# GpSimd signals the inverted blocks and their flipped copy with two semaphores instead of one, and the copies out and back are ordered anew

## The chip, the core and the metric

The kernel runs on one core of a Trainium2 chip. The metric is the device time of one execution in microseconds (us), from the first to the last instruction on any engine. The engines named below are PE (TensorE, matrix multiply), DVE (VectorE), ACT (ScalarE), POOL (GpSimd) and SP (SyncE, which here only waits and issues DMA transfers).

## What is computed

Two transformer-like layers on x of shape (8, 1024, 256), in float32. The first layer has a feed-forward block, a gated delta-rule attention over 16 heads (a recurrence over time with a 64 by 128 state per head), and the feed-forward block again; the second layer has two channel-mix blocks around a block-local softmax attention. The part that matters here is the recurrence:

```
def step(S, inp):
    q_t, k_t, v_t, a_t, b_t = inp
    kS = jnp.einsum('bhd,bhdv->bhv', k_t, S)
    kkS = jnp.einsum('bhd,bhv->bhdv', k_t, kS)
    S = a_t[..., None, None] * (S - b_t[..., None, None] * kkS) + jnp.einsum('bhd,bhv->bhdv', k_t, v_t)
    o_t = jnp.einsum('bhdv,bhd->bhv', S, q_t)
    return (S, o_t)
```

The kernel doesn't run it step by step. It takes 64 steps as a chunk; inside a chunk the corrections form a triangular system of 64 by 64 per head, and the kernel inverts its matrix once, so that a chunk is a handful of matmuls.

## The kernel before

Time is cut into 16 groups of 512 steps (8 sequences, two groups each). A group has 8 chunks of 64 steps and 8 pairs of heads, so 128 triangular matrices of 64 by 64, held for two heads at once on 128 partitions in the tile AT. Each is inverted as four 32 by 32 blocks: the two diagonal blocks by forward substitution on POOL, the block between them from these by two small matmuls on PE.

POOL wants one matrix on each partition, so SP carries the blocks through memory outside the core, in two halves of four chunks each. All these transfers are issued by SP, one after another, in `inverse_traffic`:

1. `gather(half)`: four DMAs write the diagonal blocks of AT to `cells_in`, in pieces of 32 floats (L411). One DMA loads them as the tile M, one block per partition, 128 by 1024 (L432, L436).
2. POOL substitutes in M (`substitute`, L1168 and L1171), using the tile TMP for products. `finish_cells` then sets the diagonal to 1 (L1175) and copies M with each block's rows and columns exchanged into TMP (L1177): the flipped copy.
3. `spill()`: SP writes M to `cells_out` (L418) and TMP to `cells_nat` (L419), 512 KB each.
4. `scatter(half)`: four DMAs bring the inverted blocks back from `cells_out` to the diagonals of AT (L426), two more bring half of the flipped copies from `cells_nat` to the tile ND (L428), again in pieces of 32 floats.

PE waits for all six DMAs at once (the semaphore `d_back` reaches 96, L2088 and L2089 for the first half, L2129 and L2130 for the second). Then `inverse_q` multiplies with the blocks in ND, ACT copies the result to QP, `inverse_t` multiplies with the blocks in AT, and ACT copies that into AT. These are matmuls of 32 by 32.

Around this, each engine runs a list written by hand: the end of the previous group (feed-forward and attention of the second layer, called the tail) is spread in slices, `fill(n)`, between the steps of the recurrence. PE does seven slices, waits for `d_back`, does `inverse_q`, one slice, `inverse_t`, one slice, then `keys_t(0)` and the eight chunks. A slice on PE there is one pair of gate and up matmuls (WG, WU). In program names, M, TMP, AT, ND and QP are all parts of the tile BIG.

Of the kernel before, what the change touches and what calls it, by code (L numbers as in the profile page):

```python
# [82 lines left out]
def bass_macaron(nc, x_in, w_gate, w_up, w_down, wq, wk, wv, wab, a_log, dt_bias, wo, conv_w,  # L83
                 w_qk, w_va, w_out, w_r, w_k, w_v, mu, consts, out):
    ctx = ExitStack()
    with ctx:
# [3 lines left out]
        def sem(name):  # L90


            return ctx.enter_context(nc.semaphore(name))


        def v3(ap, a):
            return ap.rearrange("p (a b) -> p a b", a=a)
# [90 lines left out]
        M, TMP = WO[:, 0:1024], WO[:, 1024:2048]  # L188
# [90 lines left out]
        m_loaded = sem("m_loaded")  # L279
        sub_done = sem("sub_done")  # L280
        spilled = sem("spilled")
        d_back = sem("d_back")
        nd_free = sem("nd_free")
        qp_ps = sem("qp_ps")
# [72 lines left out]
        cells_nat = nc.dram_tensor("cells_nat", (P, SUB * SUB), F32).ap()  # L357

        def cell_rows(scratch):

            return scratch.rearrange("(m e b) (j i) -> e b j m i", e=2, b=2, j=SUB)

        def diagonal(half, e, b):

            lo = C * e + SUB * b
            rows = AT[lo:lo + SUB, half * CELLS * C:(half + 1) * CELLS * C]
            return v3(rows, CELLS)[:, :, SUB * b:SUB * b + SUB]
# [9 lines left out]
        @block.sync  # L377
        def _(sp):
            for dst, src, _w in ints:
                sp.dma_start(dst, src).then_inc(loaded, 16)  # L380
            for dst, src in plain:
                sp.dma_start(dst[:, :], src).then_inc(loaded, 16)
            sp.dma_start(NEGA[:, :], a_log.rearrange("(o h) -> o h", o=1).broadcast_to([P, H])).then_inc(loaded, 16)
            sp.dma_start(DTB[:, :], dt_bias.rearrange("(o h) -> o h", o=1).broadcast_to([P, H])).then_inc(loaded, 16)
            def load(row):
                sp.dma_start(v3(R, NT), x_in[bass.ds(row, G), :].rearrange("(t p) d -> p t d", p=P)).then_inc(x_loaded, 16)

            def store(row, p):
                for k in range(2):
                    sp.wait_ge(x_final, 1)  # L390
                    sp.sem_inc(x_final, -1)
                    sp.dma_start(out[bass.ds(row + k * 2 * P, 2 * P), :].rearrange("(t p) d -> p t d", p=P),
                                 v3(XS[p][:, 2 * D * k:2 * D * k + 2 * D], 2)).then_inc(stored, 16)
                sp.wait_ge(stored, 32)
                sp.sem_inc(stored, -32)

            def load_qk():
                for dst, src in ((WQ, wq), (WK, wk)):
                    sp.dma_start(dst, src).then_inc(qkv_back, 16)

            def load_v():
                sp.wait_ge(x_used, 1)
                sp.sem_inc(x_used, -1)
                sp.dma_start(WV[:, :], wv).then_inc(wv_back, 16)

            def gather(half):
                sp.wait_ge(at_ready, HALF)
                sp.sem_inc(at_ready, -HALF)
                for e in range(2):
                    for b in range(2):  # L410
                        sp.dma_start(cell_rows(cells_in[half])[e, b], diagonal(half, e, b)).then_inc(gathered, 16)  # L411
                sp.wait_ge(gathered, 64)
                sp.sem_inc(gathered, -64)

            def spill():
                sp.wait_ge(sub_done, 1)
                sp.sem_inc(sub_done, -1)
                sp.dma_start(cells_out, M).then_inc(spilled, 16)  # L418
                sp.dma_start(cells_nat, TMP).then_inc(spilled, 16)  # L419
                sp.wait_ge(spilled, 32)  # L420
                sp.sem_inc(spilled, -32)

            def scatter(half):
                for e in range(2):
                    for b in range(2):
                        sp.dma_start(diagonal(half, e, b), cell_rows(cells_out)[e, b]).then_inc(d_back, 16)  # L426
                for e in range(2):
                    sp.dma_start(v3(ND[C * e:C * e + SUB, :], CELLS), cell_rows(cells_nat)[e, 0]).then_inc(d_back, 16)  # L428

            def inverse_traffic():  # L430
                gather(0)
                sp.dma_start(M, cells_in[0]).then_inc(m_loaded, 16)  # L432
                gather(1)
                spill()
                scatter(0)
                sp.dma_start(M, cells_in[1]).then_inc(m_loaded, 16)  # L436
                spill()
                sp.wait_ge(nd_free, 1)
                sp.sem_inc(nd_free, -1)
                scatter(1)  # L440
                sp.wait_ge(a_done, 1)
                sp.sem_inc(a_done, -1)
                sp.dma_start(WO[:, :], wo).then_inc(wo_back, 16)

            def next_x(row):
                sp.wait_ge(r_free, 1)
                sp.sem_inc(r_free, -1)
                load(row)

            def next_qk():  # L450
                sp.wait_ge(chunks_done, 1)
                sp.sem_inc(chunks_done, -1)
                load_qk()

            sp.wait_ge(w_cleared, 1)
            load(0)
            load_qk()
            sp.sem_inc(xs_free, 1)
            load_v()
            inverse_traffic()  # L460
            next_x(G)
            sp.wait_ge(x_final, 2)
            sp.sem_inc(x_final, -2)
            sp.sem_inc(xs_free, 1)
            next_qk()
            with sp.Fori(0, B * GROUPS // 2 - 1) as n:
                for p in range(2):
                    load_v()
                    inverse_traffic()
                    next_x(n * (2 * G) + (p + 2) * G)  # L470
                    store(n * (2 * G) + p * G, p)
                    sp.sem_inc(xs_free, 1)
                    next_qk()
            load_v()
            inverse_traffic()
            next_x(0)
            store((B * GROUPS - 2) * G, 0)
            sp.wait_ge(chunks_done, 1)
            sp.sem_inc(chunks_done, -1)
            store((B * GROUPS - 1) * G, 1)  # L480
# [570 lines left out]
        def _(pool):  # L1051
# [121 lines left out]

            def finish_cells():
                q.memset(M[:, 0:SUB * SUB:SUB + 1], 1.0)  # L1175
                pool.drain()
                q.tensor_copy(v3(TMP, SUB), M.rearrange("p (j i) -> p i j", j=SUB))  # L1177
                pool.drain().then_inc(sub_done, 1)

            def prepare():  # L1180

# [36 lines left out]
            def recurrence():  # L1218
# [6 lines left out]
                for k in range(FILL_FIRST):  # L1225
                    fill(1)
                    if k < 5:
                        substitute(21 + 2 * k, 23 + 2 * k)
                    if k == 4:
                        finish_cells()  # L1230
                pool.wait_ge(m_loaded, 16)
                pool.sem_inc(m_loaded, -16)  # L1232
                for c in range(CHUNKS + 1):
                    fill(FILL[c][0])
                    if c < 2:
                        substitute(1 + 15 * c, 8 + 15 * c)
                    if c == CHUNKS:
                        rstd(0)
                        rstd(1)
                    if c >= 1:  # L1240
                        pool.wait_ge(ms_ready, 1)
                        pool.sem_inc(ms_ready, -1)  # L1242
                        q.tensor_tensor(out=FR[:, :], in0=MS[:, :], in1=NHALF[:, :], op=ALU.pow).then_inc(fr_ready, 1)  # L1243
                    fill(FILL[c][1])
                    if c < 2:
                        substitute(8 + 15 * c, 16 + 15 * c)
                    if c == 1:
                        finish_cells()
                    fill(FILL[c][2])
# [1051 lines left out]
```

## Time and profile before

| | |
|---|---|
| median of 3 runs | 7472.01 us (7466.28 to 7480.6) |
| the profiled execution | 7487.58 us, of which its span is 7484.5 us |
| busy share of the span | PE 85%, DVE 61%, ACT 35%, POOL 30% |
| mean granted clock of PE | 0.917 of full speed |

Busy shares are averages over the 16 groups and over stages with different limits; the waits of the engine that is nearly always busy, PE, say more. The granted clock is 1.00 at 2.4 GHz and 0.50 at 1.2 GHz; means between these are stretches with both.

### The profile page before, as it was taken

Reading aid. Unit: us, or ns where it says so; the run is one execution under the profiler, and the core shown is the slowest. Engines: PE = TensorE matmul, PEld = TensorE weight load, DVE = VectorE, ACT = ScalarE, POOL = GpSimd, SP = SyncE. Lnnn points to the kernel's source line nnn. Section 1 sums busy time; section 2 is a strip of 40 time slices with the busy share of each in tenths; the row PEclk is TensorE's granted clock in tenths of the full one; section 3 lists DMA queues with packets and bytes.
Section 4 is the critical chain, followed back from the end, with each engine's and each line's share of the span. In section 5 each row is a group of like instructions: output and inputs, shape, how many; then the busy total and the mean of one; then the engine's idle time right before and its main releaser. Section 6 shows DMA issues by size and latency. Waiting matters only on the chain. (4 is left out here: it accounts for less than half of the span.)

```text
span 7484.5 us, 162627 instructions
## 1 busy us (share of the span) xinstructions
PE 6325.5 (85%) x60192; PEld 4574.5 (61%) x60192; DVE 4573.0 (61%) x9685; ACT 2618.9 (35%) x5275; POOL 2267.8 (30%) x3893
## 2 busy tenths in 40 slices
PE   7888888988889888888888888788888888888887
PEld 4665746656566665656657566565755657566575
DVE  6556675665756657565566656657556575655664
ACT  3334242332424325243242423324233252432421
POOL 2513224151331514215133241423315133151321
PEclk9899998999989999898988989899899998999998
DMA  1110001011010110001100010110101010011100
GB/s 53 33 38 22 27 31 38 29 28 34 21 36 29 32 41 22 23 29 32 41 22 27 31 36 31 22 40 21 35 29 32 30 33 23 29 32 41 22 27 5
DMA packets 376536, 226.37 MB, mean 30 GB/s; under 512 B 336896, under 2 KB 353920, under 8 KB 367488
## 3 DMA queue, kind: packets, MB, share of 16 engines
q1 hardware_dynamic: 375680, 215.29, 9.9%
q8 instruction: 496, 8.13, 0.4%
q14 instruction: 360, 2.95, 0.1%
HBM read 156.54 MB, written 58.72 MB: 29 GB/s over the span
## 5 line engine op out<-in xcount | busy, mean ns | idle before, releaser
L1580 PE MATMUL PS<-BIG 64*64 64x128 f32 (+3 forms) x23200 | 1094.5, 260 | 235.9 <-PEq L2026 105.5
L827 DVE SCALAR_TENSOR_TENSOR PS<-BIG,CW,PS 128x512 f32<-128x512 f32 x1536 | 1155.8, 753 | 215.6 <-DVEq L825 137.3
L1580 PEld LDWEIGHTS PS<-BIG 64*64 64x64 f32 (+2 forms) x23200 | 933.1, 138 | 379.9 <-issue 368.6
L1580 PE MATMUL PS<-XT,BIG 128*128 128x512 f32 x2048 | 1068.4, 655 | 50.1 <-PEq L1891 50.1
L1583 PE MATMUL PS<-CST,BIG 128*128 128x128 f32 x3536 | 558.5, 296 | 312.8 <-PEq L1658 82.8
L1583 PEld LDWEIGHTS PS<-CST,BIG 128*128 128x128 f32 x3536 | 415.8, 149 | 434.6 <-issue 417.8
L1243 POOL TENSOR_TENSOR FR<-MS,NHALF 128x8 f32<-128x8 f32 x128 | 209.9, 1640 | 1485.2 <-POOLq L1242 1303.7
L1580 PEld LDWEIGHTS PS<-XT,BIG 128*128 128x128 f32 x2048 | 400.7, 207 | 399.5 <-issue 390.3
L1089 POOL TENSOR_TENSOR RSTD<-VAR,NHALF 128x2 f32<-128x2 f32 x202 | 142.3, 704 | 1602.0 <-POOLq L1088 1595.3
L1580 PE MATMUL PS<-BIG,CST 128*128 128x256 f32 (+1 forms) x1360 | 507.8, 519 | 112.1 <-PEq L1961 98.9
L1171 POOL TENSOR_TENSOR BIG<-BIG 128x30 f32<-128x30 f32 (+14 forms) x960 | 499.9, 521 | 136.4
L1168 POOL TENSOR_TENSOR BIG<-BIG 128x30 f32<-128x30 f32 (+14 forms) x960 | 474.5, 494 | 184.4 <-POOLq L1232 52.9
L1580 PE MATMUL PS<-XT,WG 128*128 128x256 f32 (+1 forms) x1200 | 444.3, 497 | 45.2 <-PEq L1652 20.7
L1580 PE MATMUL PS<-BIG,VO 128*128 128x256 f32 x2080 | 467.1, 382 | 0.9 <-PEq L2210 0.9
L1580 PEld LDWEIGHTS PS<-BIG,CST 128*128 128x128 f32 x1360 | 266.0, 207 | 330.1 <-issue 304.3
L1580 PEld LDWEIGHTS PS<-CST,BIG 64*64 64x64 f32 (+1 forms) x4224 | 329.8, 165 | 187.8 <-issue 185.2
L1580 PEld LDWEIGHTS PS<-BIG,VO 128*128 128x128 f32 x2080 | 393.5, 190 | 66.0 <-issue 14.3
L1580 PE MATMUL PS<-XT,WU 128*128 128x256 f32 (+1 forms) x1200 | 413.8, 469 | 0.0
L958 DVE TENSOR_REDUCE MS<-BIG 128x4 f32<-128x512 f32 x256 | 174.1, 685 | 373.7 <-DVEq L957 373.6
L1415 ACT ACTIVATE BIG<-PS 128x512 f32<-128x512 f32 x512 | 304.2, 594 | 204.1 <-ACTq L1414 204.0
L1580 PE MATMUL PS<-WD,BIG 128*128 128x256 f32 x1584 | 352.5, 381 | 21.6 <-PEq L1626 18.3
L1580 PE MATMUL PS<-CST,BIG 64*64 64x64 f32 (+1 forms) x4224 | 334.1, 235 | 29.1 <-PEq L1858 20.4
(152 smaller groups left out, 10194.1 us busy)
## 6 DMA issues: line engine op xcount, KB each, us to landing
BIG<-in_wv SPq DMA_DIRECT2D x16, 2048.0 KB, 7.4
BIG<-in_wo SPq DMA_DIRECT2D x16, 2048.0 KB, 8.7
BIG<-in_wq SPq DMA_DIRECT2D x16, 1024.0 KB, 4.9
BIG<-in_wk SPq DMA_DIRECT2D x16, 1024.0 KB, 7.6
cells_in<-BIG SPq DMA_DIRECT2D x128, 128.0 KB, 2.7
BIG<-cells_in SPq DMA_DIRECT2D x32, 512.0 KB, 3.7
cells_out<-BIG SPq DMA_DIRECT2D x32, 512.0 KB, 2.6
cells_nat<-BIG SPq DMA_DIRECT2D x32, 512.0 KB, 3.6
```

The lines of the kernel that those rows point to most:

```text
L827: op = v.scalar_tensor_tensor(y, pre[:, j:j + G], CW[:, i * TAPS + j:i * TAPS + j + 1], y, ALU.mult, ALU.add)
L958: v.tensor_reduce(MS[:, 4 * x:4 * x + 4], v3(SQO[c][:, 512 * x:512 * x + 512], 4), AX, ALU.add)
L1089: q.tensor_tensor(out=RSTD[:, 2 * k:2 * k + 2], in0=VAR[:, 2 * k:2 * k + 2], in1=NHALF[:, 0:2], op=ALU.pow).then_inc(rstd_ready, 1)
L1168: q.tensor_tensor(out=tmp, in0=each(cells[:, 0:j, j], j, w), in1=over(cells[:, j, j + 1:SUB], j, w), op=ALU.mult)
L1171: q.tensor_tensor(out=cells[:, 0:j, j + 1:SUB], in0=cells[:, 0:j, j + 1:SUB], in1=tmp, op=ALU.add)
L1243: q.tensor_tensor(out=FR[:, :], in0=MS[:, :], in1=NHALF[:, :], op=ALU.pow).then_inc(fr_ready, 1)
L1415: a.activation(TH[:, (i % 2) * G:(i % 2) * G + G], conv_bank(i), ACT.Tanh, scale=0.5).then_inc(cth_ready, 1)
L1580: return nc.tensor.matmul(out_, l, r, start=start, stop=stop)
L1583: return nc.tensor.matmul(out_, in_, ident, is_transpose=True, start=True, stop=True)
```

## The change

In `finish_cells` POOL signals `sub_done` when the diagonal is set, ahead of the flipped copy, and a new semaphore `flip_done` after it. SP issues the write of M at the first signal and the write of TMP at the second. The four DMAs of the blocks then wait for the write of M alone, and the two of the flipped copies for a second new semaphore, `flip_spilled`, behind them in SP's order. PE's wait for all six stays.

```
             def spill():
                 sp.wait_ge(sub_done, 1)
                 sp.sem_inc(sub_done, -1)
                 sp.dma_start(cells_out, M).then_inc(spilled, 16)
-                sp.dma_start(cells_nat, TMP).then_inc(spilled, 16)
-                sp.wait_ge(spilled, 32)
-                sp.sem_inc(spilled, -32)
+                sp.wait_ge(flip_done, 1)
+                sp.sem_inc(flip_done, -1)
+                sp.dma_start(cells_nat, TMP).then_inc(flip_spilled, 16)
+                sp.wait_ge(spilled, 16)
+                sp.sem_inc(spilled, -16)
 
             def scatter(half):
                 for e in range(2):
                     for b in range(2):
                         sp.dma_start(diagonal(half, e, b), cell_rows(cells_out)[e, b]).then_inc(d_back, 16)
+                sp.wait_ge(flip_spilled, 16)
+                sp.sem_inc(flip_spilled, -16)
                 for e in range(2):
                     sp.dma_start(v3(ND[C * e:C * e + SUB, :], CELLS), cell_rows(cells_nat)[e, 0]).then_inc(d_back, 16)
...
             def finish_cells():
                 q.memset(M[:, 0:SUB * SUB:SUB + 1], 1.0)
-                pool.drain()
+                pool.drain().then_inc(sub_done, 1)
                 q.tensor_copy(v3(TMP, SUB), M.rearrange("p (j i) -> p i j", j=SUB))
-                pool.drain().then_inc(sub_done, 1)
+                pool.drain().then_inc(flip_done, 1)
```

SP's list before, from the second gather of a group to the reload of M; in brackets the semaphores that an issue waits for.

```order
L411 DMA cells_in<-BIG 32x32x32 [waits at_ready]
L411 DMA cells_in<-BIG 32x32x32 x3
L418 DMA cells_out<-BIG 128x1024 [waits gathered,sub_done]
L419 DMA cells_nat<-BIG 128x1024
L426 DMA BIG<-cells_out 32x32x32 [waits spilled]
L426 DMA BIG<-cells_out 32x32x32 x3
L428 DMA BIG<-cells_nat 32x32x32 x2
L436 DMA BIG<-cells_in 128x1024
```

The same stretch of SP's list in the changed kernel, whose lines stand two to six further down.

```order
L413 DMA cells_in<-BIG 32x32x32 [waits at_ready]
L413 DMA cells_in<-BIG 32x32x32 x3
L420 DMA cells_out<-BIG 128x1024 [waits gathered,sub_done]
L423 DMA cells_nat<-BIG 128x1024 [waits flip_done]
L430 DMA BIG<-cells_out 32x32x32 [waits spilled]
L430 DMA BIG<-cells_out 32x32x32 x3
L434 DMA BIG<-cells_nat 32x32x32 [waits flip_spilled]
L434 DMA BIG<-cells_nat 32x32x32
L442 DMA BIG<-cells_in 128x1024
```

No DMA has changed its place in the list. What moved is the waits: the write of TMP has one of its own, and the wait for that write stands behind the four DMAs of the blocks instead of ahead of them.

## Rows read from the trace of the kernel before

**Rows 1.** PE's waits over the whole span: us in total, times, longest.

```profile
PE PS L1580 <- PEq L2089: 56.1, 16, 5.6
PE PS L1580 <- PEq L2130: 31.5, 16, 2.0
```

**Rows 2.** SP in order of time: start, us of issuing, line, transfer, count.

```profile
248.83 0.34 SPq L418 DMA_DIRECT2D cells_out<-BIG  x1
249.21 0.43 SPq L419 DMA_DIRECT2D cells_nat<-BIG  x1
252.85 2.31 SPq L426 DMA_DIRECT2D BIG<-cells_out  x4
255.20 1.27 SPq L428 DMA_DIRECT2D BIG<-cells_nat  x2
256.52 0.92 SPq L436 DMA_DIRECT2D BIG<-cells_in  x1
...
336.38 1.23 SPq L428 DMA_DIRECT2D BIG<-cells_nat  x2
...
677.27 2.59 SPq L411 DMA_DIRECT2D cells_in<-BIG  x4
```

**Rows 3.** POOL in order of time; in brackets the idle time before and its releaser.

```profile
246.69 1.99 POOL L1177 COPY BIG<-BIG 128x1024 f32<-128x1024 f32 x1
...
291.15 0.71 POOL L1089 TENSOR_TENSOR RSTD<-VAR,NHALF 128x2 f32<-128x2 f32 x1 [23.08 <-POOLq L1088]
...
675.12 0.62 POOL L1168 TENSOR_TENSOR BIG<-BIG 128x240 f32<-128x240 f32 x1
...
677.50 0.62 POOL L1168 TENSOR_TENSOR BIG<-BIG 128x240 f32<-128x240 f32 x1 [0.93 <-POOLq L1207]
```

**Rows 4.** Stretches: busy us of PE, PEld, DVE, ACT, POOL, granted clock, DMA share, GB/s.

```profile
249.60:252.30 2.70, 2.62 (x12) 2.37 (x13) 0.00 (x0) 0.38 (x1) 0.00 (x0) 1.00 0.97 388
252.30:253.70 1.40, 1.40 (x8) 1.22 (x8) 0.00 (x0) 0.00 (x0) 0.00 (x0) 1.00 0.00 0
253.70:258.40 4.70, 3.12 (x15) 2.40 (x13) 2.84 (x9) 0.38 (x1) 0.71 (x1) 1.00 1.11 171
...
259.90:263.50 3.60, 3.57 (x129) 3.54 (x129) 0.00 (x0) 1.18 (x2) 1.74 (x6) 0.51 0.07 25
263.50:266.70 3.20, 3.20 (x9) 2.48 (x8) 0.00 (x0) 1.18 (x2) 2.46 (x6) 0.50 0.03 8
266.70:269.50 2.80, 2.80 (x132) 2.40 (x131) 0.84 (x2) 1.50 (x3) 1.09 (x3) 0.98 0.01 3
...
355.50:358.50 3.00, 3.00 (x28) 2.54 (x24) 0.00 (x0) 1.89 (x5) 0.00 (x0) 0.51 0.00 0
...
2980.70:2997.30 16.60, 14.27 (x235) 11.59 (x235) 1.31 (x4) 5.48 (x10) 5.30 (x14) 0.50 0.01 3
```

**Rows 5.** PE's matmuls in order of time, idle time before and releaser in brackets.

```profile
259.93 3.60 PE L1580 MATMUL PS<-BIG 32*32 32x32 f32 x128 [3.11 <-PEq L2089]
263.46 2.08 PE L1580 MATMUL PS<-XT,WG 128*128 128x256 f32 x4
...
267.03 2.21 PE L1580 MATMUL PS<-BIG 32*32 32x32 f32 x128
269.18 1.13 PE L1580 MATMUL PS<-XT,WG 128*128 128x256 f32 x4
...
271.10 0.68 PE L1580 MATMUL PS<-CST,KQ 64*64 64x64 f32 x16
...
353.65 4.08 PE L1580 MATMUL PS<-BIG 32*32 32x32 f32 x96 [1.97 <-PEq L2130]
...
2979.53 1.01 PE L1580 MATMUL PS<-BIG 32*32 32x32 f32 x53 [2.29 <-PEq L2089]
...
6625.11 3.13 PE L1580 MATMUL PS<-BIG 32*32 32x32 f32 x128 [2.52 <-PEq L2089]
```

**Rows 6.** DVE in order of time, idle time before and releaser in brackets.

```profile
288.87 0.69 DVE L572 SCALAR_TENSOR_TENSOR XB<-PS,XB 128x512 f32<-128x512 f32 x1 [8.91 <-DVEq L571]
```

More of the change, by code:

```diff
@@ L281, in bass_macaron @@
         spilled = sem("spilled")
+        flip_done = sem("flip_done")
+        flip_spilled = sem("flip_spilled")
         d_back = sem("d_back")
```

## The prediction

> **What bounds the kernel now.** I started from PE's waits, since PE is the engine that is nearly always busy. PE waits for the returned blocks of the first half (L2089) 16 times, once in each group, 56.1 us in all, 5.6 at the longest; for those of the second half (L2130) 16 times, 31.5 us [rows 1]. So each group has 3.5 us that PE spends on the first half's transfers. I then followed one group, the first, in order of time on SP, POOL and PE.
>
> POOL's flipped copy runs from 246.69 to 248.68 [rows 3]. SP issues the write of M at 248.83 and the write of TMP at 249.21. The next issue, the first of the blocks' way back, is at 252.85, 3.64 us later: SP stood at the wait for both writes. The four block DMAs take SP 2.31 us to issue, the two of ND 1.27 us [rows 2]. The stretches show what the DMA engines did meanwhile: 2.70 us at 388 GB/s (the two writes), 1.40 us at 0 GB/s (the writes' completion, SP's wait, the start of the next DMA), and 4.70 us at 171 GB/s (the six scatters) [rows 4]. PE starts `inverse_q` at 259.93 after 3.11 us of idle [rows 5], 11.1 us after SP's first issue; it was ready 8.0 us after it.
>
> The idle costs more than itself. The granted clock is 0.51 and 0.50 over the two stretches from 259.90 to 266.70, and 0.98 right behind them [rows 4]: PE worked at full clock before it stood idle, and after it runs at 1.2 GHz instead of 2.4 through all of `inverse_q` and the next slice. Windows over the other groups show this fall in 16 of 16; eleven half-rate stretches last 6 to 10 us, five last 16 to 17, one of which is shown at 16.60 us [rows 4].
>
> **Second half.** There the data are no news: SP issues its last ND DMAs at 336.38 for 1.23 us [rows 2], and PE comes to the wait only at 351.68, when it idles 1.97 us until 353.65 [rows 1, 5]. By the first half's pace (last ND issue ended at 256.47, PE started at 259.93, 3.46 us later) the data were there by about 341.1, so 10.6 us early. That idle ends with the bank copies that PE waits for in the line before. I count nothing for the second half; the cover is those 10.6 us, and only a delay beyond them would cost.
>
> **The change, part by part.** Three things move in the first half.
>
> *The write of M goes earlier*, into the 1.99 us of the flipped copy. One of the two writes, half of 2.70, 1.35 us, leaves the stretch behind the copy.
>
> *The blocks' way back no longer waits for the write of TMP.* SP cannot issue them earlier than the flip, since it waits for `flip_done` first, but it then issues TMP's write and, M's write being over by then, the four block DMAs at once. If the DMA engines take the work in the order of issue, TMP's write is over after 1.35 us; its 1.40 us of silence lies under the blocks' transfers (four of six scatters, 3.13 of 4.70 us), and the two ND DMAs follow without a gap. Behind the flip that is 1.35 + 4.70 = 6.05 us instead of 2.70 + 1.40 + 4.70 = 8.80. **The saving is 2.75 us a group.** Bounds: if the block DMAs mix with TMP's write so that it lands only when they are through, it is 1.35 + 3.13 + 1.40 + 1.57 = 7.45 us, a saving of 1.35. If everything else vanishes, TMP's write, one silence and the ND DMAs remain, 4.32 us, a saving of 4.48, more than most idles. I take 2.75, since both kinds come from one queue of SP and the rows of before show six DMAs of that queue flowing as one stretch.
>
> *SP's issuing* is no limit: TMP's write 0.43, blocks 2.31, ND 1.27, together 4.0 us [rows 2], and they run beside 6.05 us of data. The two new waits on SP and the earlier signal on POOL (the drain stood there before) I cost at nothing: behind SP's waits stand only the blocks, ND and the reload of M. M is reloaded earlier (before, at 256.52), which helps nobody: POOL idles 23.08 us before its RSTD at 291.15 [rows 3], and that one waits for DVE.
>
> No idle can shrink by more than itself. Fourteen of the 16 exceed 2.75; two are 2.29 and 2.52 [rows 5]. So 14 x 2.75 + 2.29 + 2.52 = **43.3 us** of waiting go. Ten groups (idles from 2.29 to 3.30) keep at most 0.55 us, six keep 0.9 to 2.9.
>
> *What of the clock.* In the first group `inverse_q` and its slice take 263.46 - 259.93 = 3.53 and 267.03 - 263.46 = 3.57 us at half rate; `inverse_t` (as many 32 by 32 matmuls) and its slice take 269.18 - 267.03 = 2.15 and 271.10 - 269.18 = 1.92 at full rate [rows 5]. A group that keeps the clock gains 7.10 - 4.07 = 3.03 us. I expect this where at most 0.55 us of idle is left, ten groups, and not in the other six: 10 x 3.03 = **30.3 us**. The 32 by 32 matmuls alone do not bring the clock down: 0.98 from 266.70 to 269.50 with a block of them in it and no idle ahead [rows 4].
>
> *Does it last to the end?* What is later in the group hangs on PE: DVE idles 8.91 us at 288.87 before it can take PE's result [rows 6], its statistics release POOL's RSTD at 291.15, and that goes back to PE. All these shift with PE, so I take the gain in full.
>
> The sum is 43.3 + 30.3 = 73.6 us. The profiled execution took 7487.6 us, 15.6 above the median, so it becomes 7414; **for the median, 7472.0 - 73.6 = 7398 us**. Differences below 0.2% (15 us) are about what a measurement of this kernel cannot tell from none.
>
> **The rivals.**
>
> (a) *The clock falls all the same.* For it: in the second half an idle of only 1.97 us and the small matmuls behind it are followed by 0.51 from 355.50 [rows 4, 5]. Against: the block of small matmuls without idle above. Then the waits alone go: 7472 - 43 = 7429.
>
> (b) *All of it goes.* If the saving is near its upper bound, all 56.1 us go and the clock holds in 16 groups: eleven times 3.03, and five long stretches at 16.6 / 6.8 x 3.03 = 7.4, 70 us. 7472 - 126 = 7346.
>
> (c) *The transfers mix.* TMP's write and the blocks' scatter share the engines, and the flip lands last: the lower bound, 16 x 1.35 = 22 us, the clock as before: 7450. For it: the DMA share is already 0.97 and 1.11 in the two stretches [rows 4], so neither leaves room for the other. Against: order of issue.
> The Trainium skill says, in "DMA: Bandwidth & Descriptors", under "Issuing engines are not separate DMA queues", that all DMAs end up on the same 16 engines and interleave there. By that rule (c) would be the outcome; the rows cannot decide it, since before no scatter was in flight beside a write of SP to memory outside.
>
> (d) *Slower: POOL's copy suffers.* The write of M now reads M while POOL copies it, and a longer copy delays TMP's write and all behind it. It decides from 2.75 us on, when the copy takes 4.7 instead of 1.99. At three times its length, 3.98 more, a group loses 1.23, the kernel 20 us: 7492. Against: a substitution step of 240 elements takes 0.62 us at 675.12 and again 0.62 at 677.50, beside the gather issued from 677.27 [rows 2, 3].
>
> (e) *It does nothing*, because something else in the group is as late and PE stands still there instead: 7472. Against: [rows 6] and the 23 us of POOL [rows 3].
>
> **How the numbers follow.** Chances: forecast 0.45, (a) 0.25, (b) 0.12, (c) 0.10, (d) 0.03, (e) 0.05. The range goes from just short of (b) to (c), 7350 to 7452, and leaves out (d), (e) and the far part of (b) and (c), under 2 in 10. Faster: forecast, (a), (b) and most of (c), 0.90; same: (e) and the rest of (c), 0.07; slower 0.03.
>
> **What would show it.** SP's issue of M's write about 2.1 us ahead of TMP's; the block DMAs right behind TMP's write; no stretch of 0 GB/s between writes and scatters; PE's wait at L2089's successor near 13 us in all instead of 56; the half-rate stretch behind `inverse_q` gone in about ten groups; the second half's wait still 2.0 us. I am wrong in the transfers if that wait stays above 30 us, in the clock if the wait goes and the half-rate stretches stay, and in the path if both go and the time does not.

## The result and the profile after

| | before | changed kernel |
|---|---|---|
| median | 7473.61 us (7466.28 to 7480.6, 4 runs) | 7417.55 us (7407.52 to 7423.8, 4 runs) |
| profiled execution | 7487.58, span 7484.5 | 7407.52, span 7405.7 |
| mean granted clock of PE | 0.917 | 0.925 |

The ratio is 0.9924, 95% interval 0.9907 to 0.9941: 56 us faster, inside the predicted range and 20 us above the predicted 7398. The profiled executions lie 80.1 us apart, because the one of before was slower than all four runs above it and that of after the fastest of its four. The changed kernel was timed on two more chips (below) at 62.6 and 70.9 us less than before.

PE's waits after the change: us in total, times, longest. L2095 and L2136 answer to [rows 1].

```profile
PE PS L1586 <- PEq L2136: 31.6, 16, 2.1
PE PS L1586 <- issue: 14.8, 12, 2.3
PE PS L1586 <- PEq L2095: 10.7, 14, 1.3
```

The first half's wait fell from 56.1 to 10.7 us, the second half's stayed. The line between them is new: idle time of PE in which it waited for nothing that the profile shows. Before, it was 4.1 us in 3 places.

SP in the first group, in order of time, to set beside [rows 2].

```profile
246.30 0.34 SPq L420 DMA_DIRECT2D cells_out<-BIG  x1
248.45 0.34 SPq L423 DMA_DIRECT2D cells_nat<-BIG  x1
249.01 3.02 SPq L430 DMA_DIRECT2D BIG<-cells_out  x4
252.15 1.56 SPq L434 DMA_DIRECT2D BIG<-cells_nat  x2
253.75 0.59 SPq L442 DMA_DIRECT2D BIG<-cells_in  x1
```

M's write is issued 2.15 us ahead of TMP's, the blocks 0.56 us behind TMP's write instead of 3.64, and ND right behind the blocks.

Stretches of the first group (the first five lines) and of the third, where PE stalled; the last three columns are granted clock, DMA share and GB/s, for comparison with [rows 4].

```profile
247.10:249.20 2.10, 2.02 (x10) 1.44 (x8) 0.98 (x3) 0.38 (x1) 1.21 (x1) 1.00 0.62 250
249.20:250.50 1.30, 1.19 (x6) 1.09 (x7) 0.00 (x0) 0.38 (x1) 0.00 (x0) 1.00 0.99 343
250.50:252.00 1.50, 1.50 (x9) 1.32 (x8) 0.00 (x0) 0.00 (x0) 0.00 (x0) 1.00 1.15 190
252.00:254.00 2.00, 2.00 (x11) 1.77 (x10) 0.00 (x0) 0.00 (x0) 0.00 (x0) 1.00 1.07 169
...
256.80:259.90 3.10, 3.10 (x132) 2.96 (x133) 2.39 (x7) 1.91 (x4) 1.95 (x6) 1.00 0.17 62
...
1154.30:1157.70 3.40, 1.01 (x54) 0.96 (x55) 2.69 (x9) 0.38 (x1) 2.08 (x7) 0.95 0.15 58
1157.70:1160.00 2.30, 2.30 (x76) 2.24 (x75) 0.00 (x0) 1.18 (x2) 1.73 (x5) 0.50 0.03 7
1160.00:1163.00 3.00, 3.00 (x7) 2.38 (x8) 0.00 (x0) 1.18 (x2) 2.17 (x5) 0.50 0.01 3
```

The silence at 0 GB/s between the writes and the scatters is gone: M's write runs beside POOL's copy (250 GB/s), TMP's write follows (343), then the scatters at 190 (with the last pieces of that write) and 169. In the first group the clock stays at 1.00. In the third it falls to 0.50 all the same, in an idle that is not a wait for data.

The two writes go in pieces of 4 KB, the scatters in pieces of 128 bytes, so the sizes show whose turn it was. The first line is for 249.2 to 250.6, the second for 251 to 252:

```profile
DMA packets 113, 0.46 MB, mean 331 GB/s; under 512 B 0, under 2 KB 0, under 8 KB 113
DMA packets 1625, 0.20 MB, mean 205 GB/s; under 512 B 1625, under 2 KB 1625, under 8 KB 1625
```

The blocks' DMAs were issued from 249.01 on, but none of their pieces moved before TMP's write was nearly through: the work was done in the order of issue.

PE's matmuls in order of time in these two groups, idle time before and releaser in brackets; compare [rows 5].

```profile
256.80 2.21 PE L1586 MATMUL PS<-BIG 32*32 32x32 f32 x128 [0.34 <-PEq L2095]
258.94 1.13 PE L1586 MATMUL PS<-XT,WG 128*128 128x256 f32 x4
...
260.87 2.21 PE L1586 MATMUL PS<-BIG 32*32 32x32 f32 x128
...
1154.34 1.01 PE L1586 MATMUL PS<-BIG 32*32 32x32 f32 x53
1157.70 2.24 PE L1586 MATMUL PS<-BIG 32*32 32x32 f32 x75 [2.35 <-issue]
1159.86 2.08 PE L1586 MATMUL PS<-XT,WG 128*128 128x256 f32 x4
```

In the first group `inverse_q` starts after 0.34 us of idle instead of 3.11, and its 128 matmuls take 2.21 instead of 3.60. In the third the data are there without any wait, but PE stands still for 2.35 us after 53 of the 128 matmuls. The DMA queues in the microsecond in which this stall begins, 1155 to 1156, show one transfer and no other:

```profile
q8 instruction: 1, 0.02, 5.5%
```

It is a load of instructions, 16 KB, which begins at 1155.30, 0.95 us after `inverse_q` started and 2.4 us before PE goes on.

The sums are clearer group by group. "Idle" is PE's wait ahead of `inverse_q`; "stretch" runs from its start to the first matmul of the chunks (S, KQ) behind it; "stall" is PE's idle with the releaser "issue" inside that stretch. All are read from PE's rows in order of time.

| group | before: idle, stretch, stall | after: idle, stretch, stall |
|---|---|---|
| 1 | 3.11, 12.31, 0 | 0.34, 9.27, 0 |
| 2 | 4.74, 13.04, 0 | 1.17, 13.40, 1.67 |
| 3 | 3.19, 12.28, 0 | 0, 14.68, 2.35 |
| 4 | 3.11, 12.31, 0 | 0.26, 10.60, 0.96 |
| 5 | 3.24, 12.26, 0 | 1.26, 15.24, 0 |
| 6 | 5.61, 12.48, 0 | 0.61, 13.96, 1.90 |
| 7 | 2.29, 18.14, 2.35 | 1.15, 10.90, 0 |
| 8 | 3.79, 16.10, 0 | 0.20, 11.41, 1.77 |
| 9 | 3.65, 16.19, 0 | 0.97, 10.91, 0 |
| 10 | 4.54, 16.10, 0 | 0.97, 15.52, 1.64 |
| 11 | 3.22, 12.29, 0 | 0, 9.27, 0 |
| 12 | 3.65, 11.84, 0 | 0.23, 10.87, 1.23 |
| 13 | 3.04, 12.32, 0 | 1.16, 9.37, 0 |
| 14 | 3.08, 16.97, 0.56 | 0.39, 14.02, 1.97 |
| 15 | 2.52, 12.29, 0 | 1.05, 10.91, 0 |
| 16 | 3.30, 12.23, 0 | 0.95, 12.47, 1.26 |
| sum | 56.1, 219.2, 2.9 | 10.7, 192.8, 14.8 |

Idle went down by 45.4 us. The stretch without its stall, which is the part that hangs on the clock (below: the clock part), went from 219.2 - 2.9 = 216.3 to 192.8 - 14.8 = 178.0, so 38.3 less, and stalls took 11.9 back: 71.8 us of the 78.8 between the two spans.

The granted clock of the changed kernel can be read group by group as well. It is 1.00 over the whole stretch in six groups (1, 4, 8, 11, 12 and 13) and falls in the other ten. Group 2, group 8 and group 16, in the terms of [rows 4]:

```profile
705.20:706.80 1.60, 1.60 (x101) 1.60 (x101) 1.52 (x5) 0.30 (x1) 0.64 (x3) 1.00 0.15 51
706.90:708.60 1.70, 0.04 (x4) 0.00 (x0) 0.10 (x1) 0.77 (x2) 1.18 (x4) 0.50 0.00 0
...
3400.40:3411.70 11.30, 9.37 (x296) 7.91 (x298) 3.61 (x11) 5.73 (x11) 6.08 (x15) 1.00 0.05 15
...
6995.90:7004.30 8.40, 7.14 (x267) 6.26 (x268) 2.66 (x7) 4.31 (x8) 5.59 (x15) 1.00 0.05 19
7004.45:7007.75 3.30, 3.30 (x22) 2.28 (x20) 0.24 (x1) 1.02 (x3) 0.07 (x1) 0.50 0.00 0
```

In group 2 the clock is down just before the stall begins (at 706.94), in group 8 it is held through 1.77 us of stalls behind the first block of small matmuls, and in group 16 it falls only behind the stall in the second block.

### The profile page after: what moved, and what is told of

Its sections match the earlier page's. It is cut to its first block and busy times, and to the rows that moved or that the text cites. A ratio compares the mean times of both kernels' runs of the same rounds, so it can differ in the third digit from the quotient of the medians.

```text
span 7405.7 us, 162691 instructions
## 1 busy us (share of the span) xinstructions
PE 6273.3 (85%) x60192; PEld 4534.7 (61%) x60192; DVE 4571.7 (62%) x9685; ACT 2619.0 (35%) x5275; POOL 2269.1 (31%) x3893
## 3 DMA queue, kind: packets, MB, share of 16 engines
q1 hardware_dynamic: 375680, 215.29, 10.2%
## 5 line engine op out<-in xcount | busy, mean ns | idle before, releaser
L1586 PE MATMUL PS<-BIG 64*64 64x128 f32 (+3 forms) x23200 | 1067.6, 255 | 203.7 <-PEq L2032 105.8
L1586 PEld LDWEIGHTS PS<-BIG 64*64 64x64 f32 (+2 forms) x23200 | 906.7, 134 | 344.8 <-issue 332.9
```

The source lines that it names most:

```text
L1586: return nc.tensor.matmul(out_, l, r, start=start, stop=stop)
```

## The experiments

All edits are made to the changed kernel. Each job ran on a chip of its own, and the ratio is to before on that chip. The first job (before 7476.76 us) held e1_early_m, e2_split_waits, e6_reload_first and the changed kernel again; the second (7483.87) e3_late_reload, e4_nd_first, e5_nd_first_late and the changed kernel again; the third (7479.0) e7_unroll2 and e8_split_again. One table for all, in the terms of the table above:

| kernel | median us | ratio, 95% | profile: idle | stretch less stall | stall |
|---|---|---|---|---|---|
| before | 7473.61 | | 56.1 | 216.3 | 2.9 |
| changed | 7417.55 | 0.9924 [0.9907, 0.9941] | 10.7 | 178.0 | 14.8 |
| c1_change_again | 7414.18 | 0.9919 [0.9904, 0.9934] | 9.6 | 175.3 | 11.0 |
| c2_change_again | 7412.97 | 0.9913 [0.9896, 0.9929] | 11.4 | 174.0 | 11.1 |
| e1_early_m | 7461.94 | 0.9974 [0.9962, 0.9985] | 36.1 | 208.5 | 10.2 |
| e2_split_waits | 7470.77 | 0.9991 [0.9982, 1.0001] | 37.5 | 205.5 | 7.2 |
| e8_split_again | 7457.65 | 0.9974 [0.9964, 0.9984] | 30.8 | 190.3 | 11.8 |
| e6_reload_first | 7465.59 | 0.9990 [0.9977, 1.0003] | 45.4 | 205.1 | 5.3 |
| e3_late_reload | 7405.58 | 0.9908 [0.9888, 0.9928] | 7.3 | 167.3 | 13.4 |
| e4_nd_first | 7402.71 | 0.9897 [0.9882, 0.9913] | 1.4 | 167.6 | 16.1 |
| e5_nd_first_late | 7402.17 | 0.9887 [0.9871, 0.9903] | 2.3 | 170.3 | 13.4 |
| e7_unroll2 | 7438.17 | 0.9948 [0.9934, 0.9963] | 7.0 | 178.8 | 12.8 |

**The changed kernel again, c1 and c2.** No edit.

> The changed kernel once more, unedited, on the same chip as its halves: 7405 to 7425 by every theory; its profile shows how far PE's wait (11 us) and its idle with no releaser (15 us) repeat.

> The changed kernel unedited, on the same chip as the three edits above: 7405 to 7425 by every theory; the edits are compared with this run.

62.6 and 70.9 us faster than before on the same chip. The idle (9.6 and 11.4) and the clock part (175.3 and 174.0) agree with the first profile, but other groups stall. The sixth group of c1 shows why. First SP in order of time:

```profile
2501.45 0.34 SPq L423 DMA_DIRECT2D cells_nat<-BIG  x1
2502.01 4.14 SPq L430 DMA_DIRECT2D BIG<-cells_out  x4
2506.26 1.16 SPq L434 DMA_DIRECT2D BIG<-cells_nat  x2
```

Then the DMA queues from 2504.2 to 2506 (packets, MB, share), and PE in order of time:

```profile
q1 hardware_dynamic: 2684, 0.34, 121.4%
q8 instruction: 1, 0.02, 3.3%
```

```profile
2510.92 2.41 PE L1586 MATMUL PS<-BIG 32*32 32x32 f32 x128 [1.39 <-PEq L2095]
```

Here the load of instructions ran early, 3.25 us behind TMP's write and among the scatters. The blocks' issues took 4.14 us instead of 3.02, PE idled 1.39 us for them, and there was no stall. In c1 the load runs so early in groups 1, 6, 7 and 11, which have its four longest idles (1.20 to 1.49) and no stall; in the first profile in groups 7, 9 and 15 (idles 0.97 to 1.15, no stall). In all others of the first profile it begins 0.95 to 1.28 us behind PE's start, 2.18 in one. In c2 it runs early in groups 3, 7, 11 and 15 (idles 1.13 to 2.25, no stall). So, by their timing, idle and stall partly stand for each other: the load holds up either the data or PE. Only partly, for groups 2, 5, 10, 13 and 16 of the first profile idle 0.95 to 1.26 us without such a load.

**e1: only the early signal.** M's write still goes out beside the copy, but all transfers back wait for both writes.

```
                 sp.wait_ge(spilled, 16)
                 sp.sem_inc(spilled, -16)
+                sp.wait_ge(flip_spilled, 16)
+                sp.sem_inc(flip_spilled, -16)
...
             def scatter(half):
...
-                sp.wait_ge(flip_spilled, 16)
-                sp.sem_inc(flip_spilled, -16)
```

> Only the write of M goes early; the blocks' way back waits for both writes, as before the change. My sum gives this half 1.35 us a group: PE's wait for the first half falls from 56 to about 34 us, the clock falls in nearly every group as before, the time comes to about 7450. Rival (the early write is what counts, the parted wait adds nothing): wait near 11 us and about 7417, as in the full change.

PE's wait for the first half in the whole kernel:

```profile
PE PS L1586 <- PEq L2095: 36.1, 16, 4.8
```

20.0 us of idle went, 1.25 a group, and the time fell by 14.8 us; it stayed 12 us above the 7450 that was named. No group kept the clock outright: the shortest stretch is 10.86, not 9.3.

**e2 and e8: only the parted waits**, run twice. POOL signals both writes after the copy, as before.

```
             def spill():
                 sp.wait_ge(sub_done, 1)
                 sp.sem_inc(sub_done, -1)
                 sp.dma_start(cells_out, M).then_inc(spilled, 16)
-                sp.wait_ge(flip_done, 1)
-                sp.sem_inc(flip_done, -1)
                 sp.dma_start(cells_nat, TMP).then_inc(flip_spilled, 16)
...
-                pool.drain().then_inc(sub_done, 1)
+                pool.drain()
                 q.tensor_copy(v3(TMP, SUB), M.rearrange("p (j i) -> p i j", j=SUB))
-                pool.drain().then_inc(flip_done, 1)
+                pool.drain().then_inc(sub_done, 1)
```

> Only the waits are parted; POOL signals both tiles after the flipped copy, as before the change. My sum gives 1.40 us a group: PE's wait for the first half about 34 us, about 7450. Rival (the parted wait does it all): wait near 11 us, about 7417. Rival (transfers in flight together only share the engines, so parting the waits gives nothing): wait 50 to 56 us, about 7472.

> The kernel with only the waits parted, once more: its time was 6 us below the kernel before, where its profile showed 18.6 us less waiting and 6.5 us less in the stretch behind. If the rest of its groups is really longer (half-rate stretches elsewhere): again 7465 to 7475 and a rest some 15 to 25 us above that of before. If it was chance of one profile: the rest within 10 us of before, and 7450 to 7460.

SP in the first group of the second run, in order of time:

```profile
250.86 0.34 SPq L419 DMA_DIRECT2D cells_out<-BIG  x1
251.24 0.43 SPq L420 DMA_DIRECT2D cells_nat<-BIG  x1
253.57 2.26 SPq L427 DMA_DIRECT2D BIG<-cells_out  x4
255.94 1.41 SPq L431 DMA_DIRECT2D BIG<-cells_nat  x2
```

The blocks are issued 2.71 us after M's write, and M's 512 KB alone now set this time. The idle fell by 18.6 and 25.3 us, 1.2 and 1.6 a group. The time fell by 6.0 us in the first job (not separable from none) and by 21.4 us in the third. In the first run's profile the part of each group behind the second half's writes was 17 us longer in all than before (5608.8 against 5592.0, from SP's rows), in the second's it was the same (5590.1). In that part PE idled 808 us in the first run, 795 in before and 797 in the second run, and stood at half rate for 795, 778 and 768 us. So the two readings differ outside the stage that was changed, in longer waits and in the clock there. The second run came out as its expectation has it for chance of one profile (the rest within 10 us of before, 7450 to 7460). But the time of the first run is the median of twelve, so what parts the two jobs stays open.

In the waits the halves add up: 20.0 and 18.6 to 25.3 us, together 38.6 to 45.3, against 45.4 for the change. In the time they give 14.8 and 6.0 or 21.4 us, 21 to 36 together, against 56 to 71 us for both. The clock is a part of what is lacking: each half alone leaves 0.65 us of idle or more in every group, one group of 16 (in e8) keeps the clock outright, and the clock part falls by 7.8 (e1) and by 10.8 or 26.0 (e2, e8), where the whole change takes 38.3 to 42.3 from it.

**e6: the reload of M ahead of ND's transfers.** It puts a wait of about the old size back while everything else of the change stays.

```
             def scatter(half):
...
+                if half == 0:
+                    sp.dma_start(M, cells_in[1]).then_inc(m_loaded, 16)
                 sp.wait_ge(flip_spilled, 16)
...
                 scatter(0)
-                sp.dma_start(M, cells_in[1]).then_inc(m_loaded, 16)
```

> The changed kernel with the reload of M (512 KB, some 1.4 us of data) issued ahead of the two ND transfers, so that PE's idle is made longer by a known amount. Wait for the first half from 11 to about 33 us. If the clock's fall hangs on the length of that idle: half-rate stretches behind it in 14 or more of 16 groups and a time of 7450 to 7465. If it hangs on the small matmuls and not on the idle: as many groups with a fall as in the change (about ten), and 7435 to 7445.

```profile
PE PS L1587 <- PEq L2096: 45.5, 16, 4.5
```

The row is PE's wait for the first half. The reload's 512 KB ahead of ND cost 35 us of idle against the first profile of the change, 2.2 a group where 1.4 were expected, and no group keeps the clock. The time is 51 us above the changed kernel on the same chip, just above the 7450 to 7465 that was named for a fall that hangs on the idle. The reload is slower than the writes: from 256.4 to 258.2, in the first group, the DMA engines did this, nearly all of it the reload.

```profile
DMA packets 118, 0.40 MB, mean 222 GB/s; under 512 B 21, under 2 KB 21, under 8 KB 118
```

At that rate 512 KB take 2.4 us (an estimate). So the order in which SP issues counts: bytes put ahead of ND delay PE by about their own time.

**e3: the reload of M later**, behind SP's wait for `nd_free`. It tests whether the load of instructions is late because it stands behind the reload.

```
                 scatter(0)
-                sp.dma_start(M, cells_in[1]).then_inc(m_loaded, 16)
-                spill()
                 sp.wait_ge(nd_free, 1)
                 sp.sem_inc(nd_free, -1)
+                sp.dma_start(M, cells_in[1]).then_inc(m_loaded, 16)
+                spill()
```

> The changed kernel with the reload of M issued only once PE has read ND, so that these 512 KB no longer follow the scatter directly. In the changed kernel PE stands still 12 times for 14.8 us with no releaser in or behind the first small matmuls, and one 16 KB instruction transfer starts in each group just when SP's transfers end. If instruction loading waits behind SP's transfers: it starts about 1.5 us earlier, these stalls fall below 8 us in all, more groups keep the clock, and the time is 10 to 25 us below the change. If instruction loading goes by PE's own progress: stalls stay at 12 to 18 us and the time within 8 us of the change.

PE in the third group, in order of time:

```profile
1157.02 1.01 PE L1586 MATMUL PS<-BIG 32*32 32x32 f32 x53
1160.37 1.86 PE L1586 MATMUL PS<-BIG 32*32 32x32 f32 x62 [2.35 <-issue]
```

The same stall, after the same 53 matmuls, 3.35 us after the start, with no reload beside it; all stalls together 13.4 us. The load was to begin about 1.5 us earlier; it begins 8.9 to 9.8 us behind TMP's write where it doesn't run early (groups 2 and 7), against 9.1 to 10.4 in the first profile of the change. That theory falls. Ten groups keep the clock here, with 7.3 us of idle. The time, 7405.58, is not separable from the change on the same chip (7412.97).

**e4 and e5: ND's transfers first.** PE needs ND for `inverse_q` and the blocks only for `inverse_t`, so ND goes first and PE waits for it alone (`nd_back`); for the blocks it waits ahead of `inverse_t`. e5 has e3's late reload as well.

```
             def scatter(half):
                 sp.wait_ge(flip_spilled, 16)
                 sp.sem_inc(flip_spilled, -16)
                 for e in range(2):
-                    sp.dma_start(v3(ND[C * e:C * e + SUB, :], CELLS), cell_rows(cells_nat)[e, 0]).then_inc(d_back, 16)
+                    sp.dma_start(v3(ND[C * e:C * e + SUB, :], CELLS), cell_rows(cells_nat)[e, 0]).then_inc(nd_back, 16)
+                sp.wait_ge(spilled, 16)
+                sp.sem_inc(spilled, -16)
+                for e in range(2):
+                    for b in range(2):
+                        sp.dma_start(diagonal(half, e, b), cell_rows(cells_out)[e, b]).then_inc(d_back, 16)
...
-                pe.wait_ge(d_back, 96)
-                pe.sem_inc(d_back, -96)
+                pe.wait_ge(nd_back, 32)
+                pe.sem_inc(nd_back, -32)
...
+                pe.wait_ge(d_back, 64)
+                pe.sem_inc(d_back, -64)
```

> The changed kernel with the two ND transfers issued ahead of the four of the blocks, and PE waiting for ND alone before inverse_q and for the blocks only before inverse_t. The wait before inverse_q falls from 11 to under 3 us and the wait before inverse_t is 0 to 3 us. If the residual idle is what still brings the clock down, three or more groups more keep it: 7390 to 7405. If the stalls without releaser bring it down, they stay or grow (15 to 25 us) and the time is 7405 to 7420.

> Both edits of the two kernels before it: ND first with parted waits on PE, and the reload of M after PE has read ND. If instruction loading waits behind SP's transfers: stalls without releaser below 10 us, 7380 to 7395, the fastest of all. If not: as the kernel with ND first, within 8 us.

PE's waits in e4, for instructions and for ND:

```profile
PE PS L1587 <- issue: 16.1, 11, 3.1
PE PS L1587 <- PEq L2096: 1.4, 1, 1.4
```

The wait for data is gone, 1.4 us in one group, and the stalls are as large as ever. By the granted clock ten groups of e4 and twelve of e5 hold 1.00 throughout, against six, five and seven in the three profiles of the changed kernel. So the idle that was left had still brought the clock down in some groups, as the first of e4's two theories has it; the six groups of e4 that fall all have a stall, as the second has it. The clock part goes from 174 to 168 and 170. At 7402.71 and 7402.17 us these are the fastest kernels of the study, faster than before by 1.0 and 1.1%; against the change on the same chip (ratio 0.9913) the intervals overlap, so the 10 us between the medians are not separable from none. What is left in the stage is mostly stalls and the clock that falls with them.

**e7: PE's loop over two groups instead of four.** It tests whether the stalls belong to places in PE's program.

```
-            with pe.Fori(0, B * GROUPS // 4) as n:
-                for _ in range(4):
+            with pe.Fori(0, B * GROUPS // 2) as n:
+                for _ in range(2):
```

> The changed kernel with PE's loop written over two groups a turn instead of four, the same instructions in the same order. In the changed kernel PE's stalls without releaser come by the group's place in the loop: every second group of four after 101 small matmuls, some third groups after 53, every fourth in or behind the second block, hardly any in the first. If they are PE running out of loaded instructions: the pattern now repeats every two groups, with stalls of about 1 to 2.6 us in one or both of the two places. If they come from something else that has a period of four groups: the pattern of four stays. Time 7395 to 7430 either way.

PE in groups 2 and 3, in order of time, and its waits for the feed-forward's input (L1614):

```profile
702.09 1.77 PE L1586 MATMUL PS<-BIG 32*32 32x32 f32 x101 [0.56 <-PEq L2095]
705.71 0.96 PE L1586 MATMUL PS<-BIG 32*32 32x32 f32 x27 [1.84 <-issue]
706.59 2.08 PE L1586 MATMUL PS<-XT,WG 128*128 128x256 f32 x4
...
1158.61 2.21 PE L1586 MATMUL PS<-BIG 32*32 32x32 f32 x128 [0.26 <-PEq L2095]
1160.75 1.13 PE L1586 MATMUL PS<-XT,WG 128*128 128x256 f32 x4
```

```profile
PE PS L1586 <- PEq L1614: 42.1, 8, 7.0
```

The stall stands behind 101 matmuls in seven of the eight even groups, 1.69 to 1.90 us each, and in none of the odd ones; the one even group without it (10) had 1.43 us of idle ahead, and its load ran early, 3.36 us behind TMP's write. All eight odd groups kept the clock, with stretches of 9.27 to 9.38; of the even ones those with a stall took 13.7 to 17.1. So the stall goes with the place in PE's loop, and the clock falls with it even in the two even groups (14 and 16) that had no idle ahead. At 7438.17 us the kernel is outside the 7395 to 7430 that was named, and by its ratio (0.9948 against 0.9913 to 0.9924) slower than the changed one. It pays 42.1 us at eight loop edges (L1614) where the changed kernel pays 16.8 at four; these 25 us are of the size of the difference, but no run shows them to be its cause.

## Why the prediction came out as it did

**The wait, predicted 43.3 us: right, 45.4 measured**, 44.7 to 46.5 in the repeated profiles. Both parts of the 2.75 us a group were seen apart: 1.35 for M's write under the copy measured 1.25 (e1), 1.40 for the silence under the blocks 1.2 and 1.6 (e2, e8). What was said to show it is there: M's write 2.15 us ahead, no stretch of 0 GB/s between writes and scatters, 10.7 us of wait where 13 were named. The sum repeats, but the groups don't follow the rule of 2.75 for each: they lost from 1.14 us of idle (group 7) to 5.00 (group 6). Of the ten that were to keep at most 0.55 us, five kept 0.95 to 1.26.

**Rival (c), the transfers mix: rejected.** It wanted the lower bound, 22 us of wait saved; 45.4 went, and the pieces of TMP's write (4 KB) are nearly through before the first of the scatters (128 bytes) moves. What the Trainium skill says in "DMA: Bandwidth & Descriptors", "Issuing engines are not separate DMA queues", that transfers interleave on the 16 engines, is not what set the time here: these transfers all come from one queue of SP and went in the order of issue. **Rival (d), POOL's copy suffers: rejected.** The copies take as long as before (1.99 us in [rows 3]):

```profile
L1183 POOL COPY BIG<-BIG x32: 1967/1991/2013, 246.3 to 7062.8; 128x1024 f32<-128x1024 f32 x32
```

The three times are the shortest, the median and the longest in ns, with M's write running beside them.

**The cover of the second half and the way to the end: right.** Its wait is 31.6 us against 31.5. From the first chunk matmul to the second half's write of TMP a group takes 56.6 us after and 56.9 before, so the shift is carried on in full up to there.

**The clock, predicted 30.3 us: its net is 26.4, 33 and 34 in the three profiles, but by another way.** The step that failed is "I expect this where at most 0.55 us of idle is left, ten groups". In the first profile six groups keep the clock (1, 4, 8, 11, 12 and 13), of which 8 and 12 were not among the ten that were named. The other ten fall. In five of these (2, 5, 7, 9 and 15) the clock fell with 0.97 to 1.26 us of idle ahead and no stall yet. In the other five (3, 6, 10, 14 and 16) it fell in or behind a stall of 1.26 to 2.35 us, which the prediction didn't have. Group 13 held the clock after 1.16 us of idle, so idle alone does not decide at this size.

Less their stalls, the six groups that keep the clock give 20.3 us, and the ten that fall 18.0, because eight of them are at half rate for a shorter time than before. The long half-rate stretches, which the forecast had left as they were, make up much of this: five stretches of 15.8 to 16.4 us less stall before, one of 15.2 (group 5) and one of 13.9 (group 10) after. So the clock part gave 38.3 instead of 30.3, and stalls took back 11.9. That the net came within 4 us of the forecast in this profile is luck: two errors nearly cancel.

**What was missing is the supply of instructions**, a bound that the wait had covered. In the stalled groups a load begins about 1 us behind PE's start, and PE goes on some 2.4 us later: a stalled first block goes on 3.36 us after its start in group 3, in e3 3.35. That PE waits for this load is read from the timing and from the place. In the three profiles of the changed kernel and in e3, groups 2, 6, 10 and 14 stall in 14 cases of 16, always after 101 matmuls; the two without a stall (c1's 6, e3's 2) are the two whose load ran early, as in e7's group 10. At the lower clock the load is hardly late: the 128 matmuls take 3.60 us [rows 5], and of all groups of before only 7, whose 53 matmuls ahead of the stall took 1.01 us as in group 3 of the changed kernel, and 14, with 0.56 us, show a stall. At the higher clock the same matmuls take 2.21 us and run ahead of the load. In before the load had also run early in four groups (2, 3, 6 and 10, 1.8 to 3.2 us behind TMP's write), of which 2, 6 and 10 have the longest idles of the table. That the stall belongs to places in the loop is shown by e7; what makes the load start early or late is open, since no run changed the program's length to try it.

**The sum.** Idle and stretch together are 275.3 us in the profile of before and 203.5, 195.9 and 196.5 in the three of the changed kernel, so 71.8 to 79.4 less, where 73.6 were forecast. The medians give 56, 63 and 71, so 8 to 17 us less than the stage does. That gap isn't settled. The three profiled executions of the changed kernel are each the fastest of their runs (7407.52, 7405.31, 7395.79), so the profiles flatter it. The rest of the kernel outside the stage (span less idle and stretch) took 7196 to 7233 us in the eleven profiles other than e7's, so it moves by that much from one execution to the next, and before was profiled once. Where the result came out above the forecast, 7418 instead of 7398, this scatter and the 12 us of stalls are of a size with the 20 us, and no single run parts them. Rival (a), 7429, was half right: the clock did fall in ten groups, but for a shorter time. Rivals (b) and (e) are out: 10.7 us of idle and ten falls remain, and the time went down.

## What to carry to other kernels

Where one wait covers two writes and only one of them is needed next, part the semaphores and signal the first write early; with transfers served in order of issue, the saving can be summed from the rows beforehand. Count what an idle of PE costs in clock as well, but credit it in full only where nearly all of the idle goes: here either half of the change was worth 6 to 21 us and both together 56 to 71. Check the sum group by group as well: it can come out while the groups don't. Once the data are early, look at dense runs of tiny matmuls for idle with no releaser, and at the DMA rows of that microsecond for a load of instructions.

## What the hardware showed beside this

- With a load of 16 KB of instructions under way, PE stood still in the midst of 128 matmuls of 32 by 32 that take 2.2 us without a pause: 1.6 to 2.6 us of idle in the three profiles of the changed kernel, and 3.36 to 3.93 us from the block's start to its continuation. In group 3 this was 3.36 us with the reload of M ahead of it, and 3.35 without (e3).
- Where in the stretch PE stood still went with what the clock did. In the three profiles of the changed kernel the granted clock fell to 0.50 in all 13 groups with a stall in the first block of small matmuls (in group 2 of the first profile just before the stall), and in one of the nine with stalls only behind that block, of 0.96 to 1.77 us. Why is open.
- Idles near 1 us were followed by a held clock in one group (1.16, stretch 9.37) and by a fall in another (0.97, stretch 10.91).
